# VectorE adds x to the finished rows in every batch; GpSimd keeps the normalisation's small numbers

**Trace summary.** One profiled execution on the slowest core, in us unless ns is written; L12 is line 12 of the kernel. 1 busy time (PEld: TensorE's weight loads), 2 busy tenths in 40 slices (PEclk: granted clock), 3 DMA queues, 4 the chain that ended last, 5 costly groups with the idle time before them and its releaser, 6 DMA issues.

```text
span 1746.0 us, 24314 instructions
## 1 busy us (share of the span) xinstructions
PE 1702.8 (98%) x7866; PEld 770.5 (44%) x7866; DVE 1508.3 (86%) x2345; ACT 1261.1 (72%) x1580; POOL 510.1 (29%) x465
## 2 busy tenths in 40 slices
PE   5999999999999999999999999999999999999998
PEld 3444444444444444444444444444444444444443
DVE  8989889798897989889897997979989699896748
ACT  7877579766797757976578766886669776697535
POOL 0003137120471305603065120741127310271002
PEclk9999999999999999999999999999999999999999
DMA  8998779977799777988779877897778987698415
GB/s 278 212 248 214 167 185 261 250 201 197 201 261 237 206 184 209 266 234 204 189 215 269 220 192 206 218 265 213 197 187 246 241 220 175 193 261 228 94 36 169
DMA packets 604654, 368.90 MB, mean 211 GB/s; under 512 B 407920, under 2 KB 538992, under 8 KB 604528
## 3 DMA queue, kind: packets, MB, share of 16 engines
q1 hardware_dynamic: 604528, 367.36, 80.0%
HBM read 235.14 MB, written 33.55 MB: 154 GB/s over the span
## 4 chain that ended last, share of the span: by engine, by line
PE 80%; DVE 7%; DMA 5%; issue 4%; ACT 3%; SPq 0%; DVEq 0%; ACTq 0%; POOLq 0%; POOL 0%
PE main L790 21%; PE main L792 21%; PE main L791 21%; PE proj L759 17%; DMA xt<-x_parts 2%; DVE prob_lo L987 1%; ACT acc L606 1%; DMA adj_sb<-in_adj 1%; DVE acc L1044 1%; DVE score L977 1%; DVE junk_d L899 1%; ACT acc L599 1%; DVE mask L1016 1%; DMA out_y<-acc 0%; DVE val_lo L999 0%
## 5 line engine op out<-in xcount | busy, mean ns | idle before, releaser
L790 PE MATMUL main<-val_hi,prob_hi 128*128 128x512 f16 x2032 | 770.5, 379 | 0.0
L792 PE MATMUL main<-val_hi,prob_lo 128*128 128x512 f16 x2032 | 770.1, 379 | 0.0
L791 PE MATMUL main<-val_lo,prob_hi 128*128 128x512 f16 x2032 | 770.1, 379 | 0.0
L759 PE MATMUL proj<-w_hi,xt 128*128 128x512 f16 x1024 | 328.2, 382 | 11.4 <-DVE val_lo L999 6.0
L987 DVE TENSOR_TENSOR prob_lo<-score,prob_hi 128x2048 f16<-128x2048 f32 x124 | 283.2, 2284 | 55.5 <-ACT prob_hi L561 55.5
L792 PEld LDWEIGHTS main<-val_hi,prob_lo 128*128 128x128 f16 x2032 | 198.8, 98 | 239.8
L790 PEld LDWEIGHTS main<-val_hi,prob_hi 128*128 128x128 f16 x2032 | 198.8, 98 | 237.6 <-issue 0.3
L791 PEld LDWEIGHTS main<-val_lo,prob_hi 128*128 128x128 f16 x2032 | 198.9, 98 | 235.9 <-issue 0.3
L1044 DVE TENSOR_TENSOR acc<-main,acc 128x512 f32<-128x512 f32 x384 | 260.6, 679 | 44.8 <-PE main L792 42.6
L977 DVE CUSTOM_DVE_ANT_0 score<-mask_t,score 128x2048 f32<-128x2048 bf16 x124 | 286.1, 2308 | 0.0
L561 ACT ACTIVATE prob_hi<-score 128x2048 f16<-128x2048 f32 x124 | 235.9, 1902 | 58.8 <-PE main L792 58.7
(11 more groups left out here) (101 smaller groups left out, 1384.5 us busy)
## 6 DMA issues: line engine op xcount, KB each, us to landing
adj_sb<-in_adj SPq DMA_DIRECT2D x256, 512.0 KB, 4.8
x_ring<-in_x SPq DMA_DIRECT2D x240, 256.0 KB, 5.2
x_sb<-in_x SPq DMA_DIRECT2D x123, 256.0 KB, 5.3
out_y<-acc SPq DMA_DIRECT2D x28, 768.0 KB, 3.9
out_y<-acc SPq DMA_DIRECT2D x21, 512.0 KB, 3.1
mask_t<-mask SPq DMA_TRANSPOSE x248, 3.3
prob_hi<-in_x SPq DMA_DIRECT2D x3, 1024.0 KB, 9.8
xt<-x_parts SPq DMA_TRANSPOSE x128, 3.8
```

The lines of the kernel that those rows point to most:

```text
L759: last = nc.tensor.matmul(proj[:, :], xt[:, pt % 2, side, k * P:(k + 1) * P], r_[:, k, :], start=(k == 0 and n == 0), stop=(k == KT - 1 an ...
L790: nc.tensor.matmul(main[k][:, :], ph, val_hi[:, first + j, :], start=(j == 0), stop=False)
L791: nc.tensor.matmul(main[k][:, :], ph, val_lo[:, first + j, :], start=False, stop=False)
L792: last = nc.tensor.matmul(main[k][:, :], pl, val_hi[:, first + j, :], start=False, stop=(j == GT - 1))
```

**Timings so far.**

| what | value |
|---|---|
| time, median of 3 | 1743.72 us (1743.52 to 1743.95) |
| the profiled execution's own time | 1747.83 us |
| its span | 1746.0 us |
| granted clock | 0.997 |
| TensorE busy | 1702.8 us (98%) |
| VectorE busy | 1508.3 us (86%) |
| ScalarE busy | 1261.1 us (72%) |
| GpSimd busy | 510.1 us (29%) |

**Task.**

```python
# x: (8, 2048, 512) f32, adj: (8, 2048, 2048) int32, W: (512, 512), a: (1024, 1)
Wh = x @ W
s_i, s_j = Wh @ a[:512, 0], Wh @ a[512:, 0]
e = leaky(s_i[:, :, None] + s_j[:, None, :])          # leaky: slope 0.2 below 0
e = where(adj > 0, e, -9e15)
att = softmax(e, axis=1)
h = leaky(einsum('bij,bjf->bif', att, Wh))
r = x + h
y = (r - mean(r)) / sqrt(var(r) + 1e-5)                # over the last axis
```

**Change tried.** The residual adds of the first seven batches leave GpSimd's step and stand at the head of VectorE's `moments`, in the same step of the pipeline. GpSimd's instructions for the scale and the offset are unchanged.

```diff
@@ gpsimd, step @@
                 e = ends(b, l, 1)
-                if e is not None:
-                    for t in ENDS[e]:
-                        wait(pool, hleaky_done, b, STEPS, t + 1)
-                        wait(pool, xres_in[t % RING], b, 16 * STEPS // RING, 16 * (t // RING + 1))
-                        nc.gpsimd.tensor_tensor(acc[:, t, :], acc[:, t, :], x_ring[:, t % RING, :], ALU.add).then_inc(resid_done, 1)
                 if e is not None:
@@ vector, moments @@
             def moments(b, e):
+                for t in ENDS[e]:
+                    wait(dve, hleaky_done, b, STEPS, t + 1)
+                    wait(dve, xres_in[t % RING], b, 16 * STEPS // RING, 16 * (t // RING + 1))
+                    nc.vector.tensor_tensor(acc[:, t, :], acc[:, t, :], x_ring[:, t % RING, :], ALU.add).then_inc(resid_done, 1)
                 for k, t in enumerate(ENDS[e]):
                     wait(dve, resid_done, b, STEPS, t + 1)
```

**Predicted.** The prediction took TensorE to bound the kernel. A 1.5 us later transpose plus 0.4 us from the step before made 1.9 us a batch, about 13 us over 7 batches: 1757 us from 1743.72, range 1747 to 1769 us.

**Effect.** New time over old: 1.013, so slower.

| | before | after |
|---|---|---|
| time, median | 1743.63 us | 1766.29 us (1761.64 to 1770.89) |
| ratio to before | | 1.013, 95% interval 1.0103 to 1.0156 |
| profiled execution: time / span | 1747.83 / 1746.0 us | 1766.03 / 1764.2 us |
| VectorE busy | 1508.3 us | 1507.1 us |
| GpSimd busy | 510.1 us | 345.8 us |

The change costs 22.7 us. Its four runs lie 9.3 us apart, so a difference of 4 or 5 us from them is hardly clear of noise. In the new kernel the lines are numbered 6 lower from the deleted GpSimd code down to the new adds, and 1 lower behind them: the projection is L753, the score L971, the split of x L1025, the add of x L1046, the normalisation L600.

What follows compares the result with a forecast made beforehand.

Steps and rivals of the forecast that it cites:

- TensorE bounds the kernel, and at a batch's end it pays for a late transposed x: Batch ends: TensorE waits only for the transposed x, 5.4 us in 8 waits; later issue is paid in full, seven times.
- The relief from GpSimd's adds lets VectorE catch up within the step: VectorE's step: split of x (1.75 us beside GpSimd's adds, else 0.74) and mask casts quicken, offsetting adds before the row adds.
- SyncE's ring loads, waiting for adds of the same set, send the transpose out 1.5 us later: SyncE's queue, batch 3: ring loads ahead of store and transpose wait for adds; transpose issued near 695 instead of 693.55 us.
- What lies outside SyncE's queue costs nothing: Not stated in the prediction; its sum held only the later transpose and an estimated 0.4 us from the step before.
- 1.9 us a batch, 13 us in all: Batch ends: some 1.5 us later transpose plus 0.4 us from the step before, over 7 batches about 13 us.
- The other side: relief gives back all that the adds take, 1740 us: VectorE and ScalarE regain the adds' time, most of 5.4 us of waits goes; about 1740 us, faster by over 0.2%: 0.09.

**Why the prediction was right in its range and only half right in its cause.**

The measured main cause is the amount of VectorE's work behind its last wait in a step. Three adds put 1.8 us between the last row add (or the low half of the value) and the moments, and the next score, for which ScalarE waits, cannot start before them. At the ends of the batches VectorE had no room for that: in five steps of the second batch's end VectorE's scores came 14.42, 13.61, 13.60, 11.77 and 12.71 us apart, 66.1 us in all, where TensorE takes 12.95 us a step. With the transpose first in SyncE's queue they were the same 66.1 us. With the adds on VectorE, and SyncE's queue out of the way, they came 15.63, 14.21 and three times 13.32 us apart, 69.8 us: 3.7 us more backlog in each batch. Half of it, 1.8 us, arose in the first two steps, behind VectorE's wait for TensorE's last rows, the rest in the loop with ScalarE. With the adds cut to 8 of 512 columns, at the same place, the five came to 66.6 us and the kernel took 1748.2 us instead of 1766.3: 18 of the 22.7 us hang on the width of the adds.

- *TensorE bounds the kernel, and at a batch's end it pays for a late transposed x.* Right. Its waits for it went from 5.4 to 20.3 us; by the starts of the projections, the seven batch ends fell 19.1 us further behind, and 1.4 us more came between them. 1.7 us of it is a stretch on the lower clock level after the longest wait, 2.94 us.
- *The relief from GpSimd's adds lets VectorE catch up within the step.* Half right. The relief was as large as could be hoped: VectorE's busy time stayed at 1507 us (1508 before) with 70.7 us of adds more. But it fell on casts and splits ahead of val_lo (the low half of the value), where VectorE then waited for ScalarE, 125.9 us in all instead of 87.4. It cancelled the adds in one of the five steps, in which VectorE had nothing to wait for (13.60 us without the adds, 13.32 us with them). In the two ahead of it a wait for TensorE's last rows stood between the relief and the adds, and in the two behind it the wait for ScalarE.
- *SyncE's ring loads, waiting for adds of the same set, send the transpose out 1.5 us later.* This is the step that failed, by its holder and by a term left out. The size of the delay was near: in batch 3 the transpose went out 6.5 us later (700.06 against 693.55 us), of which 5.4 us is what TensorE had lost ahead of that batch's end, so 1.1 us is new. But the flight, which the sum left as it was, took 7.58 us instead of 6.15 on top; over three transposes at each batch's end the issue came 0.66 us later and the flight was 0.79 us longer. And the ring loads' wait was not the only holder. With the ring loads moved behind the transpose it was issued no sooner, only its flight was as short as before, and the kernel still took 1761.9 us; with the store moved instead, 1755.2 us. The store waits for the normalisation, and that was late because ScalarE's exponential had waited for the late score; and the store, issued just ahead, lengthened the flight: without it there the flight was 4.22 us instead of 5.43. So the sum landed in its range with a good part of the cost unnamed.
- *What lies outside SyncE's queue costs nothing.* The prediction did not say so, but its sum held nothing else, and that was the deeper miss. With the transpose first in the queue the changed kernel took 1756.5 us and the kernel before, moved alike, 1738.0: 18.5 us remain between them. TensorE then waited 13.7 us for part_row, which VectorE makes for a small matmul of the next batch, most of it six to eight steps later, where it had waited 3.7. The backlog is paid at the transpose or at part_row, whichever comes first.
- *1.9 us a batch, 13 us in all.* Too small: it counted two steps of each batch end and one delay of a step's adds. TensorE waited in three steps (0.56, 2.94 and 0.51 us in batch 3, against 1.09 us in one before), since VectorE fell behind over five steps, and the ends came to 2.7 us a batch. 1766.3 us is inside the range of 1747 to 1769 us, near its upper end.
- *The other side: relief gives back all that the adds take, 1740 us.* In busy time it did; in time it did not. Even with the adds only 8 columns wide, and all of that relief, the kernel took 1748.2 us, 1.0025 of before (1.0016 to 1.0034).

The remaining 4 to 5 us fit the place, the end of VectorE's step: with the narrow adds the transpose was issued as early as before (7.91 against 7.99 us after the projection ahead) but was 0.8 us longer in flight, with the ring loads issued just ahead of it. No run parts this from the 0.16 us that a narrow add takes. With full adds right behind the score the kernel took 1753.8 us, 12.5 us less than at the end of the step: the first two steps were as short as before the change, 14.43 and 13.61 us. In the next two the adds delayed the low half of the probabilities, for which ScalarE's rectifier then waited 1.67 us. No place was tried that lies outside the loop. Nor was GpSimd's slowing of VectorE priced in time by a run of its own; only its busy time is known, from the traces.

The Trainium skill, page SBUF — State Buffer, section Who interferes with whom, says that a VectorE instruction with two inputs in SBUF contends with a GpSimd instruction that reads SBUF. The trace agrees: the split of x, with both inputs in SBUF, took up to 1765 ns beside GpSimd's adds and at most 753 ns without them, and the row adds, which read one input from PSUM, kept their mean of 679 and 680 ns. The Trainium skill, page Perfetto Trace Analysis, section Optimizing Scalar/DVE Operations, warns that moving operations between these two engines might not help. Here it moved VectorE's busy time by 1.2 us and the kernel's by 22.7 us the wrong way.

**What to carry to other kernels.**

Equal busy time is no sign of equal time. Ask where in a loop between engines the new work stands and where the relief falls: work between the last wait and the next hand-over lengthens every turn, relief ahead of a wait turns into idle time. Ask of a transfer not only when it is issued but what is issued just ahead of it. To see such a backlog, compare from step to step the starts of one instruction on the engine that got the work with those of the engine that bounds the kernel; and when a run that opens one queue gives back only half, look some steps later for the next thing that waits.

**What the runs showed of the hardware that was not expected.**

- GpSimd's 112 adds had cost VectorE almost as much as doing them itself: 68.8 us of longer casts, splits and scores against 70.7 us for the adds. On GpSimd one took 1605 ns, on VectorE 683 ns.
- The transpose of the split x was longer in flight where other transfers were issued just ahead of it: 5.43 us with ring loads and a store there, 4.63 us with the store alone, 4.22 us with the ring loads alone, means over 21.
- TensorE's clock fell to its lower level after a wait of 2.94 us in the steady part (708 to 712 us at 0.57) and the 12 matmuls of a projection took 4.46 us; after one of 2.36 us in the same execution it stayed at the upper level. With the transpose first it fell once, near 580 us, behind a wait of 1.66 us, and not behind one of 1.98 us, so the length of the last wait alone doesn't tell when it falls.
- In the kernel before, SyncE's queue order alone was worth 5.3 us: with the transpose ahead of the ring loads and the store it took 1738.0 us, 0.9972 of its time (0.996 to 0.9983).
